# A language-model tower on one core: the first three blocks reordered, two steps split by channel pairs

### What is the reference?

```
h  = embedding rows, four of them replaced
ct = concat(shift_by_one(layernorm(h)), layernorm(h))
z  = sigmoid(relu(ct @ W_act)), pairs of channels are (re, im)
z  = z / cummax over time of |z|
kv = running complex product of z over time
r  = sigmoid(relu(ct @ W_rec))
h  = h + (kv @ W_val) * r ** 4
h  = h + ternary(layernorm(h)) @ (ternary(W_ffn) + rram_variation).T
```

### Which lines change?

Seven edits, in blocks 0, 1, 2 and 4:

1. The bounding product of the `rec` weights moves ahead of the last part of block 0's `act`, and one chunk of its maximum (`rec_chunk(1)`) ahead of `even_difference(0)`. The bounding product of the `val` weights moves behind block 0's `rec`, its maximum behind `square_sum(0)`, its scale behind `modulus_scan(0)`, its high half between the two `act_copy` of block 1, its low half ahead of `parts(0)`.
2. In block 0 the clamps move ahead of `norm_bias(1)`, and `z_square(0)` ahead of `norm_odd(1)`.
3. `sines(0)` and `parts(0)` go by channel pairs, and so do `kv_hi` and `kv_lo` of blocks 0 and 1. Semaphores count by two where a step is not split.
4. In block 1 ACT does the logarithms ahead of the norms of block 2, and the exponential ahead of `squares(0)`. DVE does the sign step, the clamps, then `norm_stats(2)`, and the logarithm ratio and both scans ahead of block 2's differences. All four `rec_sigmoid(1)` follow the arctangent.
5. In block 2 ACT does the logarithms ahead of `squares(1)`, and `rec_copy(2, 0)` and the exponential ahead of the norms.
6. In block 2 DVE does the ratio and the scans ahead of `ternaries(0)`, and `gates(1, 1)` behind block 3's differences.
7. In block 4 `rec_copy(4, 0)` stands ahead of the logarithms.

The core of the diff:

```diff
             first_act_term(D3, 1, 4, 3, s_aps_odd)
+            bound(REC_W)
             first_act_term(D1, 0, 5, 4, s_aps_even)
...
-                if i == 1:
-                    bound(VAL_W)
...
                 rec_product(i)
+                if i == 0:
+                    bound(VAL_W)
...
+            def pair_sines(i):
+
+                act.preload_act_table_set("trig_and_small")
+                act.wait_ge(s_ang, i + 1)
+                for p in range(PAIRS):
+                    act.activation(cd[:, p, 1, :], cd[:, p, 0, :], ACT.Abs).then_inc(s_abs, 1)
+                    act.activation(z[:, p, 1, :], cd[:, p, 0, :], ACT.Sin).then_inc(s_sin, 1)
+                    act.wait_ge(s_abs, 2 * i + p + 1)
+                    act.activation(z[:, p, 0, :], cd[:, p, 1, :], ACT.Sin, bias=half_pi[:, :], scale=-1.0)\
+                        .then_inc(s_sin, 1)
                 act.preload_act_table_set("sigmoid_and_others")
...
             rec_copy(0, 0)
+            z_square(0)
             norm_odd(1)
+            rec_copy(0, 1)
             norm_even(1)
-            rec_copy(0, 1)
             x_hi(1, E)
-            z_square(0)
             logarithms(0)
...
             act_copy(1, 0)
+            act.wait_ge(s_sc[VAL_W], 4)
+            weight_hi(VAL_W, wval[0][:, :, :], by_k(val_nat))
             act_copy(1, 1)
             act.preload_act_table_set("natural_log_exp_and_others")
             modulus_exp(0)
-            sines(0)
-            act.wait_ge(s_sc[VAL_W], 4)
-            weight_hi(VAL_W, wval[0][:, :, :], by_k(val_nat))
-
-            kv_hi(0)
+            pair_sines(0)
+
+            for r in range(PAIRS):
+                pair_kv_hi(0, r)
             for n in range(TT):
                 z_sigmoid(1, n)
+            z_square(1)
+            logarithms(1)
             norm_odd(2)
-            z_square(1)
             norm_even(2)
...
             z_square(2)
             act.wait_ge(s_sc[FFN_W], 4)
             weight_hi(FFN_W, wffn[0][:, :, :], by_k(var_nat))
+            logarithms(2)
             squares(1)
             rec_copy(2, 0)
-            logarithms(2)
+            modulus_exp(2)
             rec_copy(2, 1)
...
                 z_square(i)
+                if i == 4:
+                    rec_copy(i, 0)
                 logarithms(i)
+                if 4 < i < LAST:
+                    rec_copy(i, 0)
                 if i < LAST:
-                    rec_copy(i, 0)
                     rec_copy(i, 1)
```

More of the change, by code:

```diff
@@ L547, in z_sigmoid @@
                 if i > 0 and n == 0:
-                    act.wait_ge(s_kvlo, i)
+                    act.wait_ge(s_kvlo, 2 * i)
                 if i > 0:
@@ L571, in kv_hi, with pair_kv_hi @@
                                z.rearrange("p r c (m q e) -> p (r c m) e q", m=NSEQ, e=2),
[L572 to L578, removed]
+                               ACT.Copy).then_inc(s_kvhi, 2)
+            def pair_kv_hi(j, r):
+                act.wait_ge(s_parts, 2 * j + r + 1)
+                if r == 0 and j > 0:
+                    act.wait_ge(s_vps, 4 * j)
                 act.activation(kv[0][:, r, :, :].rearrange("p c (m e q) -> p (c m) e q", m=NSEQ, e=2),
@@ L621, in sines @@
                 act.wait_ge(s_ang, i + 1)
-                act.activation(cd[:, :, 1, :], cd[:, :, 0, :], ACT.Abs).then_inc(s_abs, 1)
-                act.activation(z[:, :, 1, :], cd[:, :, 0, :], ACT.Sin).then_inc(s_sin, 1)
-                act.wait_ge(s_abs, i + 1)
+                act.activation(cd[:, :, 1, :], cd[:, :, 0, :], ACT.Abs).then_inc(s_abs, 2)
+                act.activation(z[:, :, 1, :], cd[:, :, 0, :], ACT.Sin).then_inc(s_sin, 2)
+                act.wait_ge(s_abs, 2 * i + 2)
                 act.activation(z[:, :, 0, :], cd[:, :, 1, :], ACT.Sin, bias=half_pi[:, :], scale=-1.0)\
-                    .then_inc(s_sin, 1)
+                    .then_inc(s_sin, 2)
+                act.preload_act_table_set("sigmoid_and_others")
+            def pair_sines(i):
[7 more added lines that the diff above has]
+                        .then_inc(s_sin, 1)
                 act.preload_act_table_set("sigmoid_and_others")
@@ L693, in _ @@
             modulus_exp(0)
-            sines(0)
-            act.wait_ge(s_sc[VAL_W], 4)
-            weight_hi(VAL_W, wval[0][:, :, :], by_k(val_nat))
-            kv_hi(0)
+            pair_sines(0)
+            for r in range(PAIRS):
+                pair_kv_hi(0, r)
             for n in range(TT):
                 z_sigmoid(1, n)
+            z_square(1)
+            logarithms(1)
             norm_odd(2)
-            z_square(1)
             norm_even(2)
             x_hi(2, E)
+            rec_copy(1, 0)
+            modulus_exp(1)
             squares(0)
-            rec_copy(1, 0)
-            logarithms(1)
             rec_copy(1, 1)
@@ L710, in _ @@
             x_hi(2, D1)
-            modulus_exp(1)
             act.preload_act_table_set("sigmoid_and_others")
-            rec_sigmoid(1, 0)
-            rec_sigmoid(1, 1)
             tangent(1)
             arctangent(1)
-            rec_sigmoid(1, 2)
-            rec_sigmoid(1, 3)
+            for n in range(TT):
+                rec_sigmoid(1, n)
             act_copy(2, 0)
@@ L721, in _ @@
             sines(1)
-            kv_hi(1)
+            for r in range(PAIRS):
+                pair_kv_hi(1, r)
             for n in range(TT):
@@ L1135, in _ @@
             reduce_angle(0)
-            dve.wait_ge(s_wval, 16)
-            largest(amax[:, VAL_W:VAL_W + 1], val_nat, s_amax[VAL_W])
-            weight_scale(VAL_W)
+            weight_lo(VAL_W, 0, wval[1][:, :, :], by_k(val_nat), wval[0][:, :, :])
             parts(0)
[L1140 to L1144, removed]
+            for r in range(PAIRS):
+                pair_kv_lo(0, r)
             dve.wait_ge(s_wffn, 16)
@@ L1148, in _ @@
             clamp_z(1, 1)
+            norm_stats(2)
+            square_sum(1)
+            norm_bias(2)
+            log_ratio(1)
+            largest_scan(1)
+            modulus_scan(1)
+            x_lo(2, E)
             dve.wait_ge(s_sign, 1)
@@ L1173, in _ @@
             weight_scale(FFN_W)
-            kv_lo(1)
+            for r in range(PAIRS):
+                pair_kv_lo(1, r)
             h1_var(0)
@@ L1188, in _ @@
             modulus_scan(2)
+            dve.wait_ge(s_wlo[FFN_W], 1)
+            ternaries(0)
             gates(1, 0)
-            gates(1, 1)
             x_lo(3, E)
@@ L1193, in _ @@
             even_difference(3)
+            gates(1, 1)
             turns(2)
```

37 lines of the change are left out of this document (15 added, 22 removed).

### What did one profiled run look like?

One profiled execution on the slowest core, in us unless ns is written; L12 is line 12 of the kernel. 1 busy time (PEld: TensorE's weight loads), 2 busy tenths in 40 slices (PEclk: granted clock), 3 DMA queues, 4 the chain that ended last, 5 costly groups with the idle time before them and its releaser, 6 DMA issues.

```text
span 837.6 us, 12289 instructions
## 1 busy us (share of the span) xinstructions
PE 791.3 (94%) x4746; PEld 466.1 (56%) x4746; DVE 721.5 (86%) x1159; ACT 574.6 (69%) x575; POOL 145.7 (17%) x114
## 2 busy tenths in 40 slices
PE   1787988989999999999999999999999999999998
PEld 0636455474663747556474755647474664747443
DVE  6799698889989999888889888888988888895897
ACT  4398856678686868678675867768586776856660
POOL 7330303003120311102020110302020030000001
PEclk9999999999999999999999999999999999999999
DMA  8843621346464634819184471908346290802023
GB/s 285 175 126 77 150 51 39 76 63 141 87 165 63 137 90 101 127 31 164 32 153 74 111 117 50 177 1 175 52 119 109 71 156 1 174 3 76 1 76 125
DMA packets 152091, 83.74 MB, mean 100 GB/s; under 512 B 138353, under 2 KB 138481, under 8 KB 152033
## 3 DMA queue, kind: packets, MB, share of 16 engines
q1 hardware_dynamic: 145280, 61.99, 36.5%
q0 software_dynamic: 5664, 18.88, 9.8%
q10 hardware_dynamic: 1088, 2.10, 0.7%
HBM read 24.28 MB, written 16.78 MB: 49 GB/s over the span
## 4 chain that ended last, share of the span: by engine, by line
PE 65%; DVE 3%; ACT 2%; issue 1%; DVEq 0%
PE bank L344 21%; PE bank L407 20%; PE bank L434 14%; PE bank L448 11%; DVE chain L824 1%; ACT chain L599 0%; DVE kv_lo L979 0%; DVE x_lo L896 0%; DVE chain L920 0%; ACT chain L604 0%; ACT bank L542 0%; ACT chain L553 0%; DVE r L988 0%; DVE h L996 0%; DVE q L1032 0%
## 5 line engine op out<-in xcount | busy, mean ns | idle before, releaser
L344 PE MATMUL bank<-xT_hi,wact_hi 128*128 128x256 f16 x768 | 116.1, 277 | 10.7 <-DMA xT_hi<-x_hi 5.4
L271 POOL DMA_INDIRECT h<-table,rows x64 | 96.0, 1500 | 146.0 <-DMA out<-h 130.2
L344 PE MATMUL bank<-xT_lo,wact_hi 128*128 128x256 f16 x768 | 114.2, 273 | 3.6 <-DMA xT_lo<-x_lo 3.6
L344 PE MATMUL bank<-xT_hi,wact_lo 128*128 128x256 f16 x768 | 114.2, 273 | 0.0
L434 PE MATMUL bank<-wval_hi,kv_hi 128*128 128x512 f16 x256 | 98.4, 384 | 8.0 <-DVE kv_lo L971 7.5
L407 PE MATMUL bank<-wrec_hi,xT_hi 128*128 128x512 f16 x384 | 100.3, 384 | 5.0 <-ACT bank L542 2.8
L407 PE MATMUL bank<-wrec_lo,xT_hi 128*128 128x512 f16 x384 | 100.3, 384 | 0.7 <-DVE wrec_lo L850 0.7
L407 PE MATMUL bank<-wrec_hi,xT_lo 128*128 128x512 f16 x384 | 98.6, 379 | 0.0
L434 PE MATMUL bank<-wval_lo,kv_hi 128*128 128x512 f16 x256 | 98.4, 384 | 0.0
L434 PE MATMUL bank<-wval_hi,kv_lo 128*128 128x512 f16 x256 | 98.2, 383 | 0.0
L448 PE MATMUL bank<-wffn_hi,q 128*128 128x512 f16 x256 | 97.0, 379 | 0.0
(11 more groups left out here) (118 smaller groups left out, 1373.9 us busy)
## 6 DMA issues: line engine op xcount, KB each, us to landing
out<-h SPq DMA_DIRECT2D x15, 1024.0 KB, 5.6
xs<-xo SPq DMA_DIRECT2D x16, 448.0 KB, 3.5
chain<-w_act SPq DMA_DIRECT2D x4, 512.0 KB, 5.2
h<-w_rec ACTq DMA_DIRECT2D x4, 512.0 KB, 6.9
h<-table,rows POOLq DMA_INDIRECT x64, 6.4
q<-w_val SPq DMA_DIRECT2D x1, 1024.0 KB, 6.8
h<-w_ffn POOLq DMA_DIRECT2D x1, 1024.0 KB, 6.4
q<-w_var POOLq DMA_DIRECT2D x1, 1024.0 KB, 8.0
```

Of the source, the lines that this page charges most:

```text
L271: pool.indirect_dma_start(h[:, j % SLOTS, t, :], None, table, bass.IndirectOffsetOnAxis(ap=rows[:, TT * j + t:TT * j + t + 1], axis=0),).t ...
L344: ins = pe.matmul(dst.rearrange("p (s t) -> p s t", s=NSEQ), wact[a][:, kind, k, c * P:(c + 1) * P], xT[i % 2][b][:, kind, :, k, :], start ...
```

### How fast was the old version?

| | before |
|---|---|
| time, median of 3 runs | 838.24 us (837.25 to 838.32) |
| time of the profiled execution | 839.44 us |
| its span, first to last instruction | 837.6 us |
| PE busy | 791.3 us (94%) |
| DVE busy | 721.5 us (86%) |
| ACT busy | 574.6 us (69%) |
| POOL busy | 145.7 us (17%) |

### Did it help?

Faster: a run takes 0.6% less time than it did.

| | before | after |
|---|---|---|
| median of 6 executions | 838.54 us (837.25 to 839.88) | 834.57 us (832.65 to 835.11) |
| time and span of the profiled execution | 839.44, 837.6 us | 834.48, 832.6 us |

The ratio is 0.994, with a 95% interval of 0.993 to 0.996. The change saves 4.0 us where the forecast's sum has 8.9 (10.4 less 1.5), and the median lies above the range. The execution at 844.89 counts as slow and is left out of the ratio given there; without it the median is 836.67, and the other eleven lie 10.9 us apart.

What follows compares the result with a forecast made beforehand. PE, busy 94% of the span, was taken as the bound, so gains lie in its waits. Span 837.6 - 10.4 (to val of block 2) + 1.5 (block 4) = 828.7; median forecast 829.3 us, 8-in-10 range 825.5 to 833.3.

Steps and rivals of the forecast that it cites:

- T0, block 0: End of block 0's kv_lo, forecast at 80.75 in place of 84.55 us: a gain of 3.8 us.
- The six half passes: Block 0's sines on ScalarE, split by channel pairs: taken as 3.35 us, bounds 3.03 to 6.06.
- the estimate of 0.56: Fixed cost of three added ScalarE passes in block 0: 0.56 us, making the end of kv_lo 0.25 later.
- kv by halves: Block 0, from the start of split kv_hi to the end of the second split kv_lo: 3.55 us.
- T0 less the bound: End of block 0's kv_lo counted from the start of PE's first bounding product; forecast 67.58 us.
- the third rival: Block 1's shift is late because the w_ffn load follows it closely: 833.3 us, or 831.3 at half; chance 0.18.
- the signs that would have shown the forecast wrong: DVE waiting for block 1's rows, six half passes over 4 us, or a PE wait in blocks 5 to 14.
- T1, block 1: End of block 1's kv_lo, forecast at 127.8 in place of 135.35 us: 7.5 gained in all.
- The second rival: Block 2's shift lands in time, so block 1 gains 1.9 us more: 827.4 us; chance 0.18.
- T2, block 2: End of block 2's kv_lo, 50.4 us after block 1's in place of 53.37; the step is worth 3.0 us.
- Block 4: PE's 2.08 us rec_copy wait becomes 3.4 us for block 5's act_copy, half clock again: a loss of 1.5 us.
- The rival that the clock stays up: Block 4's step gives 0.2 to 3.8 us instead of -1.5, so 827.6 to 824 us; chance 0.17.

Runs made afterwards that it cites:

- e8: Changed kernel with the ffn weight load and block 2's gathers held until all of block 1's transposes have landed; 832.31 us, ratio 0.990.
- e9: e8 with act_copy(5, 0) moved ahead of norm_odd(6) on ScalarE in block 5; 826.59 us, ratio 0.984.
- e12: Changed kernel with only block 2's gathers held until block 1's transposes have landed, ffn weight load left in place; 832.88 us, ratio 0.994.
- e11: Changed kernel unaltered, run a second time on a second chip; 838.08 us beside 839.09 before, ratio 0.998.
- e2: Changed kernel with only the ffn weight load held until block 1's two even-row transposes have landed, gathers left in place; 831.93 us, ratio 0.990.
- e6: Kernel before with edits 1 to 3 alone; 840.32 us, ratio 1.002.
- e3: Changed kernel without edit 7, rec_copy(4, 0) behind the logarithms again; 838.06 us, ratio 0.997.
- e1: Changed kernel with the ffn weight load and block 2's gather held until block 1's two even-row transposes have landed; 831.31 us, ratio 0.989.

### Why was the prediction wrong, step by step?

**T0, block 0** is the step that failed, as a term of the sum: a gain of 3.8 us was written down, and 0 came in the profiled execution (71.38 less the bound, as before), -7.4 in the second. Its parts on VectorE and ScalarE were right. The six half passes took 78.13 to 81.54, 3.41 us for 3.35 (so three added passes cost 0.38 us, less than the estimate of 0.56 that the prediction set beside its sum); kv by halves took 82.85 to 86.37, 3.52 for 3.55; the angle reduction, less the late start, ended within 1 us of the forecast; and where the transposes come early enough (e8, e9, e12), T0 less the bound is 67.4 to 67.6 for a forecast 67.58. What the step left out was the entry of ScalarE's chain: it took `act_copy` of block 1 to be ready as before, and so PE, and so the transposes. In their place came a wait of 4.92 us of PE for a transpose, and behind it one of 4.49 us of ScalarE for PE. The mechanism was in the prediction: the third rival had the load of the ffn weights, moved ahead by the early low halves, on the same DMA engines. But it was laid on the shift of block 1, a transfer that DVE waits for, and the shift was in time. The six transposes behind it in SyncE's queue, and the gathers behind the load in GpSimd's, were not counted in T0, and none of the signs that would have shown the forecast wrong looks at them.

How large can such a delay be? An estimate: in the changed kernel GpSimd's queue took 46.8% of 16 engines over 20 us, 9.4 us on each engine. If a transpose takes its 3.06 us and waits for all of that, it lands after 12.4 us; 11.0 were measured there. In e11 that queue took 55.4%, the same sum gives 14.1 us, and the landing took 15.3. The sum is no independent check: before, the same 592 packets took 31.9% of the same stretch, so their time grows with the crowd, and a part of the 9.4 us is itself waiting.

Why the transposes wait so long is argued and not shown. The page "DMA: Bandwidth & Descriptors" of the Trainium skill, section on queues, rings and completion order, says that each DMA engine takes turns between queues by packets. By that rule a transfer of many small packets would wait behind nearly all packets of one with few large ones, and the order of sizes here agrees: SyncE's queue moved 6434 packets for 1.86 MB in that stretch, GpSimd's 592 for 2.10 MB.

**T1, block 1**: in the order of work right, in size 1.8 us too careful. The gain of 3.7 of its own was 5.5 (45.26 for 47.05). The second rival is what happened. The shift was issued at 97.22, 10.84 us after T0 (forecast 10.8), DVE was ready 17.86 after T0 (17.7), and the rows were there. They had landed 7.0 us after the issue, at 104.2, where the forecast took 8.8 (100.4 less 91.6); DVE came to them at 104.24, so they were only just in time. PE's wait at val of block 1, 2.88 us, came as forecast.

**T2, block 2**: right. T2 - T1 is 50.56 in the changed kernel, 50.43 alone, for 50.4, and PE's list has no wait left there in the changed kernel.

**Block 4**: right in sign, size and place. The wait of 2.08 went, one of 3.73 came (3.4 forecast), the clock was at 0.50 behind it, and 1.55 us were lost behind T2 for a forecast 1.5. The rival that the clock stays up fell.

Together: the edits taken alone change the time by +0.2% (block 0), -0.6% (block 1), -0.3% (block 2) and +0.2% (edit 7), -0.5% in sum, where the whole change has -0.6% on one chip and -0.2% on the other.

### What carries over to other kernels?

When an edit brings a step forward, follow everything that waits for that step, and for each transfer among them look at which transfers it now goes out ahead of, in every queue, not only the one nearest on the chain. A bulk load and a set of gathers without a deadline belong behind the small transfers that the matmul waits for: held back 17 us, they cost T1 - T0 at most 1.0 us here (e8), and T0 less the first bound was 4.0 us shorter than in the changed kernel. And a wait that ends with a copy on another engine is moved, not removed, when only the copy ahead of it is hurried; move both (e9).

### What was not expected of the hardware?

- A DMA transpose of 128 x 1024 fp16 landed 3.0 to 3.7 us after its issue with no load or gather about it (e8, e9), and 5.0 with four gathers about it (e2). PE could begin on it 7.5 us after the issue behind a 1 MB load (e12), and 11.1 to 16.7 with both (the changed kernel 11.1, e6 13.4, e11 15.4, e3 16.7). The changed kernel and e11 are the same program.
- Equal waits are not followed by equal stretches of half clock. About the 3.73 us at `act_copy` of block 5 it lasted 3.4 us in the changed kernel and 6.8 in e1, e2, e8 and e12. Behind 2.08 us at `rec_copy` of block 4 the kernel before had one, and behind 2.14 us at the same place e3 had none; behind 2.12 us at 86.43 the changed kernel had none.
- The start varies: the first bound came between 13.2 and 15.2 us. The last wait of VectorE ahead of it is for the gathered rows of block 0 (0.48 us in the changed kernel, 0.76 before), whose statistics stand in its queue ahead of the last maximum of the act weights. What decides how late they come is open.
